# A new table of planned times for a three-layer decoder, and mean and variance in two buffers

### Which function is being tuned?

```python
x = layernorm(x + attn(x) @ W_proj + b_proj)              # causal softmax
x = layernorm(x + xattn(x, ctx, mask) @ wo.T + bo)        # keys masked
gate = softmax(x @ W_gate + b_gate); top_g, top_i = top_k(gate, 2)
combine = sum(one_hot(top_i, 8) * top_g[..., None], axis=2)
moe = einsum('bsef,bse->bsf', einsum('bsd,edf->bsef', x, W_experts) + b_experts, combine)
x = layernorm(x + attn(x) + moe)
```

### What does the change do?

The tables PERIOD, TIMES, SHIFTS, PIECE_TIMES and BIAS_TIMES get other numbers throughout; the code that sorts them stays. The mean and variance, held for each layer before, are held in two buffers taken in turn by items, with a wait on each side of them. In the first layer, the table's kinds around the row maxima and the tail kinds of the third layer read:

```diff
-PERIOD = [16.59, 18.07, 24.92]
+PERIOD = [16.58, 18.31, 28.89]
 # layer 0
-"qs": [-32.46, -27.28, -27.08], "ks": [-34.95, -31.62, -29.41],
-"s1": [-18.74, -18.35, -14.65, -12.7, -12.08, -9.68, -6.67, -5.3],
-"nm": [-3.92], "maxt": [-3.48], "mt": [-3.62], "ml": [-6.67],
-"s2": [1.02, 2.19, 3.01, 3.75, 5.15, 7.75, 7.96, 9.16],
+"qs": [-39.72, -37.97, -36.09], "ks": [-42.64, -37.29, -36.71],
+"s1": [-20.14, -20.07, -14.75, -13.23, -12.61, -10.8, -9.36, -7.79],
+"nm": [-5.97], "maxt": [-4.17], "mt": [-4.84], "ml": [-16.39],
+"s2": [0.99, 1.53, 2.5, 3.12, 4.08, 5.78, 6.36, 7.84],
 # layer 1
-"s1": [-18.28, ..., -7.52], "nm": [-5.99], "s2": [1.56, ..., 10.0]
+"s1": [-17.93, ..., -6.06], "nm": [-4.5], "s2": [2.14, ..., 10.6]
 # layer 2
-"stat": [25.94], "rs": [20.03], "norm": [32.29], "store": [27.66]
+"stat": [31.98], "rs": [68.7], "norm": [56.02], "store": [70.9]
...
-        MV = sb("mean_var", [P, NL, PB, 2])
+        MV = sb("mean_var", [P, 2, PB, 2])
...
                 link(ins, carried=True)
-                for b in range(PB):
-                    ins = dve.bn_aggr(MV[:, l, b, :], ST[:, l, b, :])
+                if n >= 2:
+                    dve.wait_ge(ve_done, n - 1)
+                for b in range(PB):
+                    ins = dve.bn_aggr(MV[:, n % 2, b, :], ST[:, l, b, :])
                 ins.then_inc(mv_done, 1)
...
                 pool.wait_ge(mv_done, n + 1)
-                pool.tensor_tensor(VE[:, l, :], MV[:, l, :, 1], EPSC[:, :], ALU.add)
-                pool.tensor_tensor(NEG[:, l, :], ZERO[:, :], MV[:, l, :, 0], ALU.subtract).then_inc(ve_done, 1)
+                if n:
+                    pool.wait_ge(rs_done, n)
+                pool.tensor_tensor(VE[:, l, :], MV[:, n % 2, :, 1], EPSC[:, :], ALU.add)
+                pool.tensor_tensor(NEG[:, l, :], ZERO[:, :], MV[:, n % 2, :, 0], ALU.subtract).then_inc(ve_done, 1)
```

More of the change, by code:

```diff
@@ L60 @@
 RB_COLS = 2 * D + E
-PERIOD = [16.59, 18.07, 24.92]
+PERIOD = [16.58, 18.31, 28.89]
 TIMES = [
[4 rows of a table removed]
-     "max": [-18.73, -18.28, -13.85, -12.08, -10.39, -8.09, -5.87, -4.3], "nm": [-3.92], "maxt": [-3.48],
[4 rows of a table removed]
-     "norm": [31.53], "causal": [2.74, 3.79, 3.8, 4.61, 6.05, 8.11, 9.52, 10.06], "va": [-15.89]},
[4 rows of a table removed]
-     "max": [-16.75, -15.08, -14.32, -12.04, -11.47, -8.29, -8.01, -6.18], "nm": [-5.99], "maxt": [-2.95],
[9 rows of a table removed]
-     "max": [-26.31, -24.84, -23.6, -21.09, -16.38, -15.43, -13.63, -11.69], "nm": [-7.43], "maxt": [-6.94],
[3 rows of a table removed]
[L95 to L98, removed]
[21 rows of a table added]
+     [-26.68, -26.02, -21.93, -17.06, -16.67, -15.33, -10.66, -8.06], "max": [-25.4, -23.25, -21.75, -12.95,
+     -12.4, -10.94, -9.99, -5.99], "nm": [-3.72], "maxt": [-4.28], "mt": [-2.02], "ml": [-7.3], "s2": [1.92,
+     4.62, 7.29, 9.16, 10.36, 10.87, 15.81, 16.0], "exp": [1.71, 3.64, 7.12, 9.59, 9.86, 13.44, 18.61, 20.74],
+     "pv": [13.55, 22.93], "za": [15.64, 23.83], "zT": [19.82, 27.92], "z": [21.74, 28.18], "xt": [-58.56], "xh":
+     [-57.24], "xl": [-55.93], "gexp": [-23.28], "gtop": [-19.98], "gateT": [-13.95], "cbt": [-10.22], "bias":
+     [-8.55], "eb": [-5.3], "expert": [-5.65, -4.92, -0.7, 1.0, 7.55, 10.57, 12.4, 19.24], "combine": [-2.94,
+     -1.62, 0.44, 4.39, 14.7, 17.39, 20.76, 22.8], "zadd": [25.24, 28.83], "stat": [31.98], "rs": [68.7], "norm":
+     [56.02], "store": [70.9]},
 ]
 SHIFTS = {
[9 rows of a table removed]
[9 rows of a table added]
 }
 PIECES = ["qk1", "vo1", "qk2", "vg2", "e0", "e1", "e2", "e3"]
-PIECE_TIMES = [(20.0, 50.0, 52.0), (54.0, 82.0, 84.0), (90.0, 114.0, 116.0), (120.0, 146.0, 148.0),
-               (150.0, 178.0, 180.0), (182.0, 210.0, 212.0), (270.0, 300.0, 302.0), (304.0, 332.0, 334.0)]
-BIAS_TIMES = [(-14.0, -12.5), (130.0, 132.0)]
+PIECE_TIMES = [(2.66, 41.04, 44.25), (42.91, 75.59, 78.22), (83.74, 108.08, 112.42), (113.82, 132.86, 144.04), (141.3, 174.57, 179.3), (169.82, 207.21, 211.26), (260.47, 275.88, 300.34), (313.27, 332.29, 336.11)]
+BIAS_TIMES = [(-36.51, -3.51), (134.24, 143.56)]
 def starts():
```

### Where does the old version spend its time?

The page is one execution under the profiler, slowest core; times in us unless marked ns, Lnnn a source line. Parts: engine busy times, 40 slices in busy tenths (PEclk is TensorE's granted clock), DMA queues, the critical chain, the costliest instruction groups (busy, mean ns, idle before and its releaser), DMA issues.

```text
span 911.1 us, 28486 instructions
## 1 busy us (share of the span) xinstructions
PE 870.2 (96%) x10018; PEld 742.2 (81%) x10018; DVE 768.8 (84%) x3509; ACT 586.2 (64%) x1211; POOL 426.6 (47%) x588
## 2 busy tenths in 40 slices
PE   7899999999989999999999999999999999999996
PEld 4788788888878888888888788888888888888874
DVE  3788888899888988788887988888888888888985
ACT  5578878787778878788777654444455544455533
POOL 7688787898774535445453322222222222222201
PEclk9999999999999999999999999999999999999999
DMA  6666555564634534444343222232232223332200
GB/s 185 185 168 168 143 165 154 164 166 129 163 109 125 153 101 124 124 118 129 106 128 91 76 54 72 83 83 82 83 83 83 83 82 83 83 83 76 77 26 25
DMA packets 98268, 100.58 MB, mean 110 GB/s; under 512 B 10704, under 2 KB 90704, under 8 KB 98128
## 3 DMA queue, kind: packets, MB, share of 16 engines
q1 hardware_dynamic: 98128, 98.77, 39.3%
HBM read 18.25 MB, written 4.19 MB: 25 GB/s over the span
## 4 chain that ended last, share of the span: by engine, by line
PE 72%; issue 8%; DMA 7%; DVE 6%; ACT 5%; POOL 1%; SPq 1%; ACTq 0%; POOLq 0%; DVEq 0%
PE work L516 37%; PE work L659 9%; PE scores L636 8%; PE max_scores L613 7%; DMA q_stack<-neg_max_t 5%; PE work L668 3%; PE scores L639 2%; ACT attn L819 2%; DVE max_scores L986 1%; PE work L541 1%; SPq L443 1%; PE work L624 1%; DMA q_stack<-q_parts 1%; DMA k_stack<-k_parts 1%; PE work L522 1%
## 5 line engine op out<-in xcount | busy, mean ns | idle before, releaser
L986 DVE CUSTOM_DVE_ANT_0 max_scores<-max_scores,mask_qk 128x128 f32<-128x128 f32 x872 | 223.4, 324 | 37.6 <-PE max_scores L613 37.6
L819 ACT ACTIVATE attn<-scores 128x512 f32<-128x512 f32 x384 | 214.3, 595 | 55.5 <-PE scores L636 49.2
L636 PE MATMUL scores<-q_stack,k_stack 128*128 128x128 bf16 x1536 | 141.2, 220 | 12.2 <-DMA q_stack<-neg_max_t 8.8
L613 PE MATMUL max_scores<-k_stack,q_stack 126*128 126x128 bf16 x1536 | 145.3, 220 | 5.5 <-DMA q_stack<-q_parts 2.2
L613 PEld LDWEIGHTS max_scores<-k_stack,q_stack 126*128 126x128 bf16 x1536 | 99.3, 98 | 37.9 <-issue 18.2
L1100 POOL TENSOR_TENSOR q_full<-q_full,q_parts 128x512 f32<-128x512 f32 x48 | 56.2, 1172 | 153.9 <-ACT q_parts L777 153.7
L1059 DVE SCALAR_TENSOR_TENSOR x_all<-work,combine,x_all 128x256 f32<-128x256 f32 x256 | 121.5, 480 | 6.6 <-PE work L516 1.9
L986 DVE DVE_READ_ACCUMULATOR2_ANT neg_max<- 128x1 f32 x872 | 123.1, 141 | 0.0
L989 DVE TENSOR_REDUCE neg_max<-max_scores 128x4 f32<-128x512 f32 x166 | 112.3, 680 | 11.9 <-PE max_scores L616 9.2
L636 PEld LDWEIGHTS scores<-q_stack,k_stack 128*128 128x128 bf16 x1536 | 96.6, 97 | 30.9 <-DMA q_stack<-neg_max_t 15.0
L516 PE MATMUL work<-split_hi,w_hi 128*128 128x256 f32 x384 | 115.1, 300 | 3.8 <-DVE split_lo L888 3.3
(11 more groups left out here) (126 smaller groups left out, 2094.1 us busy)
## 6 DMA issues: line engine op xcount, KB each, us to landing
k_stack<-k_parts SPq DMA_DIRECT2D x288, 128.0 KB, 2.7
q_stack<-q_parts SPq DMA_DIRECT2D x288, 128.0 KB, 2.5
in_t<-in_xt SPq DMA_DIRECT2D x16, 256.0 KB, 3.1
x_all<-in_x SPq DMA_DIRECT2D x16, 256.0 KB, 3.0
in_t<-in_ct SPq DMA_DIRECT2D x16, 256.0 KB, 3.4
out<-x_all SPq DMA_DIRECT2D x16, 256.0 KB, 2.2
stage<-in_e SPq DMA_DIRECT2D x4, 512.0 KB, 4.8
stage<-in_qk SPq DMA_DIRECT2D x2, 512.0 KB, 4.4
```

What stands on the lines that cost most here:

```text
L613: mm = pe.matmul(dst[:, b, h2, :], head(QS, n, 2 * p + h2, b, ROWS), head(KS, n, 2 * p + h2, b, ROWS), start=(b + h2 == 0), stop=(b + h2 = ...
L636: mm = pe.matmul(dst[:, b, h2, :], head(KS, n, 2 * p + h2, b, rows), head(QS, n, 2 * p + h2, b, rows), start=(b + h2 == 0), stop=(b + h2 = ...
L819: act.activation(attn("exp", n, p)[:, :, :], SS[g % 2][:, :, :, :].rearrange("k b h q -> k (b h) q"), ACT.Exp).then_inc(probs_done, 1)
L986: ins = dve.tensor_tensor_reduce(scores, scores, MQ[l][:, :], -1.0, HUGE, ALU.add, ALU.min, NM[n % 2][:, b, h:h + 1])
```

### How fast was the old version?

| | us |
|---|---|
| median of 3 runs | 913.86 (913.62 to 915.08) |
| the profiled execution | 912.93 |
| its span | 911.1 |
| TensorE busy in the span | 870.2 (96%) |
| VectorE busy | 768.8 (84%) |
| ScalarE busy | 586.2 (64%) |
| GpSimd busy | 426.6 (47%) |

### What was expected?

The prediction took TensorE to bound the kernel, unequally: busy 99.26 us of 100 in the third layer, 95.29 in mid first layer. From 913.9 us, 5 us of waiting go and 1 us returns: 910.0 us, range 903 to 918.

### What happened to the run time?

Run time went down by 1.6%.

The kernel after took 899.49 us (median, 899.01 to 900.99) beside 914.47 us for the kernel before on the same chip: ratio 0.9835, 95% interval 0.9813 to 0.9857, faster by 15 us. The profiled execution's span is 897.5 us instead of 911.1.

The account below looks back on a forecast made before the run.

Parts of the forecast that it names:

- Faster, because TensorE waits in a loop for the row maxima to land in the query stack, and the new table gives them more lead: First two layers: 7.5 us in 19 waits; first layer's planned lead from last first-pass score 8.78 instead of 6.32; chance 0.58.
- About 5 of the 7.5 us of waiting go, 1 us comes back: 910 us: First two layers' maxima wait: about 5 us goes, 1 us returns as new waits elsewhere; 913.9 - 5 + 1 = 910.
- In the second layer the planned gaps ahead of the scores shrink by about 1 us, so it may win nothing: Second layer: planned gaps from last first-pass score and negated maxima to first second-pass score shrink about 1 us; perhaps no gain.
- The lead of the maxima as a cause of its own: First two layers: more planned lead for the row maxima was expected to remove about 5 us of TensorE's 7.5 us wait.
- The third layer has nothing to win, and the two buffers cost next to nothing: Third layer: reordering can win 0.7 us per 100; one wait and two-deep mean and variance buffer cost next to nothing.
- The way to slower: ScalarE's order in the loop, or SyncE held back by waiting early for the maxima: Two layers: late exponentials or held-back stack loads cost 0.2 us in each of 32 items, 920 us; slower: 0.26.

### Why was the prediction wrong in size, and where?

The main cause of the 15 us is that the new table makes TensorE's order and those of the other engines fit one another in the first two layers, so that TensorE waits less between its matmuls; its work and the third layer's pace stay the same. The second layer shows it best: its item goes from 15.92 to 15.33 us, the third layer's stays at 23.8. Neither half suffices. With TensorE's order alone put into the kernel before, the kernel took 924.4 us and the second layer's item 16.27; with TensorE's old order in the kernel after, 942.5 us and 17.39. The first layer goes the same way: from its item 4 to the second layer's first items (item 17) the kernel took 198.1 us before and 195.3 after, 204.4 with TensorE's order alone and 206.1 with the other engines' alone. That VectorE, ScalarE and GpSimd each have a part in the other half is read from where TensorE waits when they are left in the old order; no set of changes short of the whole table gave the gain.

Point by point:

- *Faster, because TensorE waits in a loop for the row maxima to land in the query stack, and the new table gives them more lead.* Direction and mechanism hold as a necessary part. From the transpose of the maxima to the first score that needs them, 2.8 to 2.9 us lay in most items of the second layer before, which is the length of the copy and the DMA, and 4.1 to 4.3 us lie there after; TensorE's waits in the profile, from 57 to 550 us, hold none for the maxima any more, where they held 7.5 us before. With this lead taken back on TensorE alone, the kernel after took 915.4 us, no better than the kernel before. The place was wrong, though: in the first layer, where the gain was put, 4.9 us of this wait went from 57 to 250 us, but 2.4 came back ahead of the transposes of z and 1.5 ahead of first-pass scores, and the layer's item went from 14.91 to 14.77 us only.
- *About 5 of the 7.5 us of waiting go, 1 us comes back: 910 us.* This is the step that failed, the term for the gain, which was mis-sized: 15 us went. Of TensorE's listed waits from 57 to 550 us all 7.5 us for the maxima went instead of 5; some 5 us came back instead of 1 (2.2 ahead of the transposes of z, 2.1 ahead of first-pass scores, the rest ahead of the transposes of the maxima); and some 6 us of other waits went, for exponentials (1.6), the gate's weights (1.4) and key stacks (0.9) above all, which the sum put at nothing. That is 8.2 us in all (17.1 to 8.9), and the rest of the gain is not among TensorE's listed waits: the listed wait was taken for the size of the loss, and TensorE's share of busy time (95 us in 100) for the room, and both understate it. A matmul's row is drawn 220 to 280 ns long for most kinds while the next one of its kind starts 55 to 120 ns later, so a wait must outlast the drawn tail before it counts as idle. TensorE's busy time in the 100 us from 150 to 250 rose by only 0.8 us, and from 340 to 450 us by 1.5 us in 110, that is about 0.2 us an item, while the item became 0.59 us shorter. Counted from the start of one matmul to the start of the next, only 0.23 us of the 0.59 stood ahead of the scores that need the maxima. The Trainium skill, "Perfetto Trace Analysis", section "Identifying the Most-Contended Engine", says that TensorE's matmul busy share is no good measure of its distance to the roofline, and points to the useful floating-point rate and to the busy share of weight loads instead. The trace agrees on weight loads: from 340 to 450 us the busy time of weight loads went up by 3.7% (93.8 to 97.3 us), as the items came 3.8% faster (15.92 / 15.33), and that of matmuls by 1.4%.
- *In the second layer the planned gaps ahead of the scores shrink by about 1 us, so it may win nothing.* Wrong: it won most, 6.5 us over 11 items. The gap in planned microseconds says nothing of the gap in time, since the times only sort. What counts is which work the sort puts between: here the key projection of the item two ahead and one more first-pass group.
- *The lead of the maxima as a cause of its own.* The sum treated it as if it could be had alone. With the key projection alone moved ahead in the kernel before, the wait for the maxima went in the second layer and the kernel took 922.7 us: the projection was missed among the later score passes, where it had covered VectorE's row maxima and ScalarE's exponentials. With TensorE's and VectorE's new orders in the kernel before, its second layer's item was 15.91 us, no shorter than the 15.92 before, and value products waited for exponentials; with ScalarE's added as well it was 15.98 us, and the maxima's parts came late because GpSimd's residual sum ran at the same time (0.51 and 0.67 us for operations of 0.17 and 0.19). In the kernel after the residual sum is over by then. That this last piece closes the gap is read from the traces; neither it nor SyncE's order was moved.
- *The third layer has nothing to win, and the two buffers cost next to nothing.* The first holds, 23.81 and 23.80 us an item. The buffers were not run alone; in the trace of the kernel after VectorE never waits for GpSimd, so their wait is not seen to cost.
- *The way to slower: ScalarE's order in the loop, or SyncE held back by waiting early for the maxima.* Neither is seen where it was feared: from 57 to 550 us TensorE's listed waits of second-pass scores for exponentials fell from 1.6 us to none, and those for the key and query stacks from 2.1 to 1.2. At the start the key stack holds TensorE up for 5.3 us at once, 6.8 us at the lower clock (0.50 granted) follow, and the first item's exponentials come 3.2 us later; it is made good within five items. Whether SyncE's early wait is the reason was not tried, and with the first layer's table unchanged one kernel's first exponentials came 2.2 us later too.

Left open: the passage from the second to the third layer gave 3.0 us (from item 28 to item 33, 92.5 to 89.5 us). With the lead of the maxima taken back on TensorE alone it took 91.8 us, so most of it hangs on that lead; no run took it apart further. In the first layer no run moved the other engines' orders one by one, so which of them counts there is open as well.

### What carries over to other kernels?

In a kernel whose engines are coupled by short buffers, an order is one object: moving one block on one engine moved the wait, and none of the partial steps tried made the kernel faster, although the whole gave 1.6%. To find out what an order is worth, count from the start of one matmul to the start of the next, and look at what waits behind weight loads, not at the busy share or the list of TensorE's idle time alone. A latency through ScalarE and a DMA, 2.8 to 2.9 us here, needs that much independent work of TensorE sorted behind its start, without taking that work from a place where it already covers another engine.

### What did the runs show of the hardware?

VectorE's two small operations on the maxima (128x32), a cast and a subtraction, took 0.17 and 0.19 us by themselves, and 0.51 and 0.67 us while GpSimd added two 128x256 tiles; the long row maxima, which read scores from PSUM and a mask from SBUF, keep their mean of 324 ns in both kernels, and in the kernel after it is under them that GpSimd's sum runs. The Trainium skill, "SBUF — State Buffer", section "Who interferes with whom", has VectorE and GpSimd contend for one shared port pair, an exclusive lock, when VectorE copies in a two-port mode or reads two inputs from SBUF while GpSimd reads there too. The trace agrees for both operations: one is a copy, the other has two SBUF inputs, and each ends about 0.05 us behind one of GpSimd's two additions (406.47 behind 406.43 us, 407.17 behind 407.11), as if it had waited for it. That the copy ran in a two-port mode no row shows.

At the start of the kernel after TensorE stood still for 5.3 us, and the granted clock was 0.50, the lower of its two levels (1.2 and 2.4 GHz), from 24.6 to 31.4 us; in the kernel before a wait of 2.8 us came ahead of 3.4 us at the lower level.
